# Causal attention with a gated residual: the gate, the residual sum and the normalisation are divided anew between the engines, and the last join of row maxima is a reduction

**Profile.** How to read it: one execution, slowest core, us unless ns; L and a number is a source line. 1 busy time by engine, 2 the same in 40 slices (tenths; PEclk the granted TensorE clock), 3 DMA queues, 4 the chain that set the end, 5 groups by cost and what they waited for, 6 DMA issues and landing times.

```text
span 1072.4 us, 31505 instructions
## 1 busy us (share of the span) xinstructions
PE 988.4 (92%) x11553; PEld 818.0 (76%) x11553; DVE 945.3 (88%) x2378; ACT 911.3 (85%) x1811; POOL 798.1 (74%) x1042
## 2 busy tenths in 40 slices
PE   3799998999999999999999999999999999999997
PEld 2478886877787877887777778787778787777776
DVE  5888998889899999899989899989989998988882
ACT  2579997888889888999888899988898988889885
POOL 1168887677778777788777788877777877777886
PEclk9899998999999999999999999999999999999997
DMA  4122220222111222111222212122211122221110
GB/s 104 40 46 48 44 41 14 44 43 44 35 30 44 44 44 43 31 35 24 44 44 63 44 22 44 24 44 44 44 35 31 25 43 44 44 43 32 34 24 6
DMA packets 24073, 42.29 MB, mean 39 GB/s; under 512 B 6752, under 2 KB 19824, under 8 KB 19824
## 3 DMA queue, kind: packets, MB, share of 16 engines
q1 hardware_dynamic: 23920, 40.28, 18.0%
HBM read 4.36 MB, written 2.10 MB: 6 GB/s over the span
## 4 chain that ended last, share of the span: by engine, by line
PE 61%; DVE 27%; issue 6%; POOL 3%; DMA 1%; SPq 1%; ACT 1%; POOLq 0%; DVEq 0%; ACTq 0%
PE bank L795 13%; PE bank L814 11%; PE bank L764 9%; PE bank L765 8%; DVE bank L571 7%; PE bank L849 5%; DVE mx L575 5%; PE bank L742 4%; DVE QB L642 4%; DVE mx L580 4%; PE bank L743 3%; PE bank L744 3%; POOL p_lo L425 2%; PE bank L843 2%; DVE KA L642 2%
## 5 line engine op out<-in xcount | busy, mean ns | idle before, releaser
L425 POOL TENSOR_TENSOR p_lo<-probs,p_hi 128x512 f16<-128x512 f32 (+1 forms) x640 | 671.3, 1072 | 12.4 <-ACT p_hi L467 1.7
L456 ACT ACTIVATE probs<-bank 128x512 f32<-128x512 f32 (+1 forms) x640 | 337.3, 553 | 52.9 <-PE bank L765 43.4
L467 ACT ACTIVATE p_hi<-probs 128x512 f16<-128x512 f32 (+1 forms) x640 | 350.8, 585 | 7.0 <-PE bank L795 5.7
L439 POOL TENSOR_SCALAR_AFFINE_SELECT probs<-probs 128x128 f32<-128x128 f32 (+1 forms) x384 | 127.9, 334 | 240.9 <-ACT probs L456 235.8
L795 PEld LDWEIGHTS bank<-V,p_hi 128*128 128x128 f16 x5120 | 251.7, 99 | 62.9 <-issue 41.0
L795 PE MATMUL bank<-V,p_hi 128*128 128x65 f16 (+1 forms) x5120 | 289.5, 195 | 2.1 <-POOL p_lo L425 2.1
L764 PE MATMUL bank<-QA,KA 128*128 128x512 f32 (+3 forms) x768 | 285.9, 381 | 1.2 <-ACT probs L456 0.6
L795 PE MATMUL bank<-V,p_lo 128*128 128x65 f16 x2560 | 274.1, 194 | 0.0
L571 DVE CUSTOM_DVE_ANT_0 bank<-bank,causal 128x128 f32<-128x128 f32 (+3 forms) x512 | 248.0, 498 | 25.1 <-PE bank L814 22.2
L765 PE MATMUL bank<-QB,KB 65*128 65x512 f32 (+3 forms) x768 | 265.1, 349 | 0.0
L814 PE MATMUL bank<-KA,QA 128*128 128x512 f32 (+3 forms) x768 | 232.0, 362 | 21.1 <-issue 6.8
(11 more groups left out here) (102 smaller groups left out, 1121.4 us busy)
## 6 DMA issues: line engine op xcount, KB each, us to landing
QA<-QA SPq DMA_DIRECT2D x32, 512.0 KB, 4.2
KB<-KA SPq DMA_DIRECT2D x32, 512.0 KB, 4.6
x_sb<-in_L_attn_x_dram SPq DMA_DIRECT2D x4, 512.0 KB, 6.3
out_dram<-out_sb SPq DMA_DIRECT2D x32, 64.0 KB, 4.4
QB<-neg_max SPq DMA_DIRECT2D x64, 4.0 KB
w_nat<-in_L_attn_Wq_dram SPq DMA_DIRECT2D x8, 64.0 KB, 2.6
w_nat<-in_L_attn_Wk_dram SPq DMA_DIRECT2D x8, 64.0 KB, 3.1
wv_all<-in_L_attn_Wv_dram SPq DMA_DIRECT2D x1, 512.0 KB, 5.5
```

The costliest lines, as they stand in the source:

```text
L425: inc(pool.tensor_tensor(out=p_lo[:, n % PART_SLOTS, P:P + cols], in0=probs[:, n % SLOTS, 0:cols], in1=p_hi[:, n % PART_SLOTS, P:P + cols] ...
L439: inc(pool.affine_select(out=diag, in_=diag, compare_op=ALU.is_ge, fill=0.0, base=0, pattern=[[0, len(segments)], [1, P]], channel_multipl ...
L456: inc(nc.scalar.activation(probs[:, n % SLOTS, 0:cols], score_ps[n % 2][:, 0:cols], ACT.Exp, scale=1.0 / SCALE), probs_ready)
L467: inc(nc.scalar.activation(p_hi[:, n % PART_SLOTS, P:P + cols], probs[:, n % SLOTS, 0:cols], ACT.Copy), p_hi_ready)
```

**Starting point.**

| | before |
|---|---|
| time, median of 3 (range) | 1074.2 us (1071.93 to 1074.37) |
| the profiled execution: its time, its span | 1074.12 us, 1072.4 us |
| mean granted TensorE clock | 0.983 |
| busy: PE, DVE, ACT, POOL | 92%, 88%, 85%, 74% |
| first 50 us: PE busy, DVE busy, POOL busy | 27.59 us, 34.93 us, 6.16 us |
| 200 to 900 us: PE busy, DVE busy | 663.83 us, 640.27 us |
| last 32 us: PE busy | 25.10 us |
| chain that ended last, by engine | PE 61%, DVE 27%, issue 6%, POOL 3% |
| DVE, small groups: lines 718, 726, 618 | 11.7 us, 10.1 us, 14.6 us |
| DVE, line 687, out_sb from PSUM | 9.3 us, mean 292 ns |

**Computes.**

```python
# x: (4, 1024, 128) f32; 16 heads of 64; Wq, Wk, Wv: (16, 64, 128)
xn = (x - mean(x)) / sqrt(var(x) + 1e-5)                 # over the last axis
q, k, v = einsum('bse,hde->bhsd', xn, W) + b             # three times
scores = where(causal, -inf, einsum('bhsd,bhtd->bhst', q, k) / 8)
att = softmax(scores) / 8
s = einsum('bhst,bhtd->bhsd', att, v).reshape(b, s, 1024) @ proj
w = simulate_quantize_int4(kernel)                       # 128 x 128
g = silu(xn @ w + bias + (xn @ a) @ b)
return x + s * g
```

**Modification.**

- The maxima of the two halves of the keys of rows 4 to 7 are written to adjacent columns of a new tile mx_half, and one reduce_max over the innermost axis writes four columns of mx; before, a tensor_tensor took the maximum of two groups of four columns of mx.
- The gate was y * max(y >= 0, exp(-abs(y))) / (1 + exp(-abs(y))), with two ACT steps and five DVE steps. It is now y / (1 + exp(-max(y, -87))): max on POOL, exp on ACT, + 1 on POOL, reciprocal on DVE, product on POOL. The scale v_unscale is applied in the product with the projection.
- The residual sum (out) and the normalisation (norm) are POOL steps.
- AT, V_AT and ONCE are new for all engines; the pieces and the tiles are the same.

```diff
-        mx = sb("mx", [P, 2, 12])
+        mx = sb("mx", [P, 2, T])
+        mx_half = sb("mx_half", [P, 2, 4, 2])
...
+        g_div = sb("g_div", [P, P])
+        g_low = sb("g_low", [P, P])
...
# POOL
+                elif kind == "g_low":
+
+                    wait(pool, g_y_ready, u, 1)
+                    wait(pool, g_exp_ready, u, 0)
+                    inc(pool.tensor_scalar(g_low[:, :], gate_sb[:, par, :], G_LOW, None, ALU.max), g_low_ready)
+                elif kind == "g_den":
+
+                    wait(pool, g_exp_ready, u, 1)
+                    wait(pool, g_div_ready, u, 0)
+                    inc(pool.tensor_scalar(g_den[:, :], g_exp[:, :], 1.0, None, ALU.add), g_den_ready)
+                elif kind == "g_silu":
+
+                    wait(pool, g_div_ready, u, 1)
+                    inc(pool.tensor_tensor(out=gate_sb[:, par, :], in0=gate_sb[:, par, :], in1=g_div[:, :], op=ALU.mult), gate_set)
+                elif kind == "out":
+
+                    wait(pool, gated, u, 1)
+                    inc(pool.tensor_tensor(out=out_sb[:, par, :], in0=out_sb[:, par, :], in1=x_sb[:, u % (2 * T), :],
+                                           op=ALU.add), out_ready)
+                elif kind == "norm":
+
+                    if n == 0:
+                        pool.wait_ge(s_x[0], 16)
+                    pool.wait_ge(s["rstd_done"], n + 1)
+                    for t in range(n * T, (n + 1) * T):
+                        pool.tensor_scalar(xn[:, t % T, :], x_sb[:, t % (2 * T), :], mv[:, t, 0:1], mv[:, t, 1:2],
+                                           ALU.subtract, ALU.mult).then_inc(s["xn_done"], 1)
# ACT
-                    wait(act, g_steps, u, 1)
-                    wait(act, gate_set, u, 0)
-                    inc(nc.scalar.activation(g_exp[:, :], gate_sb[:, par, :], ACT.Abs), g_abs_ready)
-                    wait(act, g_abs_ready, u, 1)
-                    inc(nc.scalar.activation(g_exp[:, :], g_exp[:, :], ACT.Exp, scale=-1.0), g_exp_ready)
+                    wait(act, g_low_ready, u, 1)
+                    wait(act, g_den_ready, u, 0)
+                    inc(nc.scalar.activation(g_exp[:, :], g_low[:, :], ACT.Exp, scale=-1.0), g_exp_ready)
# DVE
-                col = i if diagonal else T + i - 4
+                to = mx[:, h, i:i + 1] if i < 4 else mx_half[:, h, i - 4, int(diagonal):int(diagonal) + 1]
...
-                    inc(nc.vector.tensor_tensor(out=mx[:, h, 4:8], in0=mx[:, h, 4:8], in1=mx[:, h, 8:12], op=ALU.max),
-                        mx_ready)
+                    inc(nc.vector.reduce_max(mx[:, h, 4:8], mx_half[:, h, :, :], AX.X), mx_ready)
...
-                    inc(nc.vector.tensor_tensor(out=out_sb[:, par, :], in0=turn_bank(("proj", u, 0))[:, 0:E],
-                                                in1=gate_sb[:, par, :], op=ALU.mult), gated)
-                    wait(dve, gated, u, 1)
-                    inc(nc.vector.tensor_tensor(out=out_sb[:, par, :], in0=out_sb[:, par, :],
-                                                in1=x_sb[:, u % (2 * T), :], op=ALU.add),
-                        out_ready)
+                    inc(nc.vector.scalar_tensor_tensor(out=out_sb[:, par, :], in0=turn_bank(("proj", u, 0))[:, 0:E],
+                                                       scalar=v_unscale[:, 0:1], in1=gate_sb[:, par, :], op0=ALU.mult,
+                                                       op1=ALU.mult), gated)
...
-                elif kind == "silu":
-
-
-                    if n == 0:
-                        wait(dve, g_exp_ready, u, 1)
-                        inc(nc.vector.tensor_scalar(g_den[:, :], g_exp[:, :], 1.0, None, ALU.add), g_steps)
-                        wait(dve, g_steps, u, 2)
-                        inc(nc.vector.scalar_tensor_tensor(out=g_exp[:, :], in0=gate_sb[:, par, :], scalar=0.0, in1=g_exp[:, :],
-                                                           op0=ALU.is_ge, op1=ALU.max), g_steps)
-                    elif n == 1:
-                        inc(nc.vector.reciprocal(g_den[:, :], g_den[:, :]), g_steps)
-                    else:
-                        wait(dve, g_steps, u, 4)
-                        inc(nc.vector.tensor_tensor(out=gate_sb[:, par, :], in0=gate_sb[:, par, :], in1=g_exp[:, :], op=ALU.mult), g_steps)
-                        wait(dve, g_steps, u, 5)
-
-                        inc(nc.vector.scalar_tensor_tensor(out=gate_sb[:, par, :], in0=gate_sb[:, par, :], scalar=v_unscale[:, 0:1],
-                                                           in1=g_den[:, :], op0=ALU.mult, op1=ALU.mult), gate_set)
+                elif kind == "g_div":
+
+                    wait(dve, g_den_ready, u, 1)
+                    inc(nc.vector.reciprocal(g_div[:, :], g_den[:, :]), g_div_ready)
```

Of the order tables, the steps of the output tile and the start on DVE and POOL:

```diff
# AT, dve
-        "neg_max": (-4.49, 2.06),
-        "g_y": (14.77,),
-        "silu": (20.37, 21.69, 24.84),
-        "out": (25.88,),
+        "neg_max": (-5.05, 5.24),
+        "g_y": (22.1,),
+        "out": (27.41,),
+        "g_div": (24.74,),
# AT, pool
+        "g_low": (21.33,),
+        "g_den": (24.13,),
+        "g_silu": (27.55,),
+        "out": (30.94,),
# ONCE, dve
-    "dve": [(-48.84, "stats", 0, 0), (-35.74, "w", 0, 0), (-33.69, "norm", 0, 0), (-31.92, "v_bound", 0, 0),
+    "dve": [(-56.01, "stats", 0, 0), (-44.61, "w", 0, 0), (-53.34, "v_bound", 0, 0), (-29.97, "xT", 0, 0),
...
-        (5.75, "wv", 1, 0), (-39.74, "kmax", 0, 0), (7.63, "gk", 0, 0), (9.21, "gk", 0, 1),
+        (-10.08, "wv", 1, 0), (-35.35, "kmax", 0, 0), (5.83, "gk", 0, 0), (6.44, "gk", 0, 1),
# ONCE, pool
-    "pool": [(-14.14, "stats", 0, 0), (68.87, "stats", 0, 1), (225.66, "stats", 0, 2), (367.08, "stats", 0, 3)],
+    "pool": [(-32.77, "norm", 0, 0), (76.04, "norm", 0, 1), (226.93, "norm", 0, 2), (383.88, "norm", 0, 3),
+        (-64.79, "stats", 0, 0), (63.57, "stats", 0, 1), (222.42, "stats", 0, 2), (364.25, "stats", 0, 3)],
```

More of the change, by code:

```diff
@@ L44 @@
 GAIN = 32.0
+G_LOW = -87.0
 UNITS = B * HP
@@ L58 @@
     "pe": {
[L59 to L69, removed]
+        "score": (-0.66, 0.51, 1.36, 1.97, 2.61, 3.99, 4.69, 4.84, 7.28, 7.96, 10.88, 11.43, 12.4, 13.53, 14.41,
+            15.03, 15.38, 16.5, 17.39, 18),
+        "pv": (5.61, 6.33, 7.35, 8.86, 9.57, 11.52, 12.34, 12.76, 13, 14.57, 15.33, 15.94, 17.01, 18.94, 18.94,
+            21.39, 21.47, 21.47, 22.91, 22.91),
+        "max": (-9.99, -9.84, -8.71, -8.49, -7.37, -6.65, -6.65, -6.11, -5.47, -5.2, -5.02, -4.7, -3.66, -2.13,
+            -1.77, -1.25, 0.54, 1.26, 1.9, 2.05, 3.29, 4, 4.68, 4.81),
@@ L70 @@
+        "maxT": (-3.27, 7.71),
+        "qk": (-20.55, -16.97, -15.34, -10.49),
+        "zT": (18.27, 26.88),
+        "proj": (28.99,),
+        "gate": (21.66,),
     },
     "act": {
[L72 to L75, removed]
@@ L76 @@
-        "qk": (-17.88, -13.19, -12.61, -11.19),
-        "zT_copy": (20.22, 25.75),
-        "g_exp": (18.57,),
+        "score": (-0.72, 3.48, 3.48, 3.62, 4.6, 5.52, 6.36, 6.47, 7.85, 8.2, 9.72, 11.88, 11.88, 12.95, 14.83, 15.03,
+            15.32, 16, 17.84, 18.66),
+        "split": (3.55, 3.8, 4.14, 4.31, 5.42, 6.62, 8, 8.22, 8.46, 12.07, 12.2, 12.68, 12.68, 13.73, 15.03, 15.71,
+            17.44, 17.99, 19.23, 20.95),
+        "qk": (-20.19, -14.38, -12.75, -11.68),
+        "zT_copy": (18.41, 26.73),
@@ L79 @@
+        "g_exp": (24.69,),
     },
     "dve": {
[L81 to L84, removed]
-        "neg_max": (-4.49, 2.06),
-        "g_y": (14.77,),
-        "silu": (20.37, 21.69, 24.84),
-        "out": (25.88,),
+        "max": (-12.05, -11.95, -11.16, -11.01, -8.93, -8.53, -8.53, -8.41, -8.11, -7.58, -7.58, -7.13, -4.97, -2.87,
+            -2.03, -1.79, 0.14, 0.91, 1.23, 1.77, 2.99, 3.58, 3.75, 3.93),
@@ L89 @@
+        "qk_lo": (-18.96, -15.86, -13.58, -11.12),
+        "z": (4.56, 12.91, 15.5, 22.57),
+        "neg_max": (-5.05, 5.24),
+        "g_y": (22.1,),
+        "out": (27.41,),
+        "g_div": (24.74,),
     },
     "pool": {
[L91 to L94, removed]
+        "score": (-1.22, -0.65, -0.21, -0.03, 0.19, 4.86, 6.9, 7.4, 7.97, 10.01, 11.48, 11.78, 11.78, 11.99, 11.99,
+            12.01, 15.55, 15.74, 16.5, 17.56),
@@ L95 @@
+        "split": (0.61, 1.51, 1.51, 3.09, 6.48, 6.93, 8.73, 10.2, 11.01, 12, 12.57, 13.83, 13.83, 13.83, 15, 16.1,
+            16.62, 16.62, 18.68, 19.13),
+        "g_low": (21.33,),
+        "g_den": (24.13,),
+        "g_silu": (27.55,),
+        "out": (30.94,),
     },
     "sp": {
-        "qk": (-16.52, -16.52, -15.58, -10.75),
-        "neg_max": (2.64, 3.07),
-        "out": (30.18,),
+        "qk": (-47.55, -47.39, -37.63, -36.66),
+        "neg_max": (-31.33, -26.3),
+        "out": (24.49,),
@@ L104 @@
     "pe": {
-        "v": (8.55, 10.85),
+        "v": (4.89, 11.45),
     },
     "act": {
-        "v1": (8.3, 11.44),
+        "v1": (6.61, 9.81),
     },
     "dve": {
-        "v2": (6.18, 8.25),
+        "v2": (4.55, 10),
     },
@@ L115 @@
 ONCE = {
[14 rows of a table removed]
```

(48 more changed lines are left out.)

**After the run.** The edit saved 5.4% of the run time.

The kernel after takes 1014.92 us (median of 4 runs, 1014.84 to 1018.78), against 1074.28 us for the kernel before in the same comparison: a ratio of 0.9461, 95% interval 0.9435 to 0.9487. The change saves 59 us.

The account below looks back on a forecast made before the run. TensorE, tied to DVE, was taken as the bound; about 20 us from the join, 8 us of steady idle time and 3 us at the start sum to 31 us, so 1074 - 31 = 1043 us, range 1024 to 1062 us.

Parts of the forecast that it names:

- the join is held by POOL and would fall to 150 to 250 ns: DVE's four-column join of the maxima: waits for POOL at 687 ns; a one-input reduction saves about 0.45 us each.
- the DVE operations with both inputs in SBUF are all long: On DVE: operations with two SBUF inputs (1084, 991, 830 ns) wait for POOL, against 292 ns for line 687, reading PSUM.
- about 20 us of TensorE's waits: At TensorE's wait for the join, 25.5 us in 50 waits: the shorter join saves about 20 us.
- a floor of 988 + 32 = 1020 us: Whole kernel: near 988 us of busy TensorE plus some 32 us of ramp and tail, 1020 us at least.
- the operations taken off DVE bring 8 us more: Steady part: less DVE work removes 8 us of the remaining 16 us or so of TensorE idle time.
- DVE at about 785 us: DVE's busy time: loses 173 us, gets back some 12 us for the reduction, falls from 945 to about 785 us.
- the normalisation on POOL saves 3 us at the start: Start, where TensorE waits 10.1 us for normalised x: on POOL it no longer stands behind DVE's loads, about 3 us.
- POOL at 852 us: POOL's busy time: four steps a unit at 334 ns, 43 us, and normalisation, 11 us, raise 798 to about 852 us.
- The way to a slower kernel, POOL standing at its new steps: POOL waits for projection or gate, subtractions come late, TensorE stalls 1 us a unit net: about 1090 us; slower given 0.08.

**Why the prediction was wrong in size.**

The forecast was 1043 us, 31 us saved; measured were 1014.9 us, 59 us saved. The main cause of the measured outcome is the last join of the row maxima. As a tensor_tensor with two inputs in SBUF, of four columns, it waited until the instruction that POOL was executing had ended; as a one-input reduction it does not. With the join changed alone the kernel took 1014.0 us, against 1073.8 for the kernel before: 60 us, all of the gain.

- **That the join is held by POOL and would fall to 150 to 250 ns: right.** It fell from 687 to 162 ns on average. In the trace of before its minimum was 161 ns, its maximum 1132, and each of the 58 joins that were lengthened ended 15 to 24 ns behind a POOL instruction. The reading beside it, that the DVE operations with both inputs in SBUF are all long, was too simple: line 726 has two such inputs and took 316 ns on average, while line 548, a tensor_scalar with one, was held too and took 1099 ns.
- **That this is worth about 20 us of TensorE's waits: the term that was mis-sized, and the step that failed.** With the join changed alone the kernel got 60 us faster. I took what the list of waits puts down to the join, 25.5 us, for its price. But the join stands in what I read as a loop: the maxima go to TensorE's transpose and from there to the scores, TensorE's fixed list stops at the transpose, and what it does late comes late to DVE again. No run shows the loop itself; what the lateness costs is measured. With a plain 528 ns of DVE work put in front of the short join, the kernel took 1059.1 us; with the same work just behind it, 1021.7 us. The 37 us between are the price of 64 times half a microsecond of lateness (0.53 us x 64 = 34 us), in full, while the list of TensorE's waits in the slower of the two shows only 17 us at the transpose. Of the 60 us these two kernels bring back 45: 37 for the lateness and 8 for the added work as such. The other 14 or so stay open; the varying length of the hold is likely.
- **That TensorE's busy time is fixed and gives a floor of 988 + 32 = 1020 us: wrong.** The kernel after runs below it. The same 11553 matmuls counted 988.4 us before, 966.8 with the join changed alone and 969.0 after, at mean granted clocks of 0.981 to 0.985. The lengths of the single matmul records add up to 2854 us before and 2848 us with the join changed alone, so they did not get shorter but overlap more (the profile models their ends). The span of the profiled execution fell from 1072.4 to 1011.9 us with the join changed alone; 39 us of that are idle time of TensorE and 22 us busy time. As I read it, a wait costs the overlap around it too. In the steady part 5.2% of idle time became 1%, yet the matmuls per microsecond rose by 7%.
- **That the operations taken off DVE bring 8 us more: no measurable gain on top of the join.** The kernel with the join changed alone and the kernel with everything differ by 1 us (1014.0 and 1014.9); in both TensorE is busy for 99% of the time from 200 to 900 us, and I take this for the limit that ends the gain, though no run tests it. DVE's load was not the limit: 33 us of added DVE work off the path of the maxima cost 8 us. What the rest of the change brings is tolerance: with the old join put back into the kernel after it took 1032.1 us, 17 us more and not 60.
- **DVE at about 785 us: mis-sized.** It measured 820 us. The rows were added up as if they stood one behind the other. The lengths of all DVE instructions add up to 1089 us before and 930 us after, 160 us less, as the rows say; but neighbours overlap in the record, and the busy time fell by 125 us only.
- **That the normalisation on POOL saves 3 us at the start: no.** TensorE's wait for the normalised x went from 12.5 to 14.5 us. POOL takes 794 ns on average for one tile and DVE took 526.
- **POOL at 852 us: too low, without effect on the time.** It measured 873 us, since the moved steps took 456 to 535 ns each and not 334. "GPSIMD Engine Reference" of the Trainium skill, section "8. Key points", calls DVE about twice as fast for elementwise work; here the residual sum took 459 ns on POOL and 292 ns, its minimum, on DVE when it was not held, 1.6 times, and adding 1 in the gate took 535 ns on POOL and 216 ns at least on DVE, 2.5 times.
- **The way to a slower kernel, POOL standing at its new steps: real, and avoided by the new tables.** With the same operations in the old tables and the new POOL steps set in by hand, the kernel took 1237.9 us and POOL stood 280 us at three of those steps; in the kernel after it was idle for 36 us in front of all four. The time named for this way did not follow from its terms: 1 us in each of the 32 units gives 1074 + 32 = 1106 us, not 1090. The new tables with the old operations, whose missing places were set by hand, took 1090.5 us, so the order was no gain by itself.

**What to carry to other kernels.**

A short DVE operation that reads SBUF, on a path between engines, deserves a look at its minimum beside its mean: here 161 against 687 ns. Where the mean is several times the minimum and POOL is busy, look for a form that is not held. Here that was a reduction over operands laid side by side, 160 to 164 ns in all 64 cases; one input alone is no guarantee, as a one-input tensor_scalar took 1099 ns beside POOL and 226 ns without it. And price a late step by what its lateness costs the kernel, not by the wait that the profile puts down to it: half a microsecond of work in front of each hand-over cost 45 us, the same work behind it 8 us.

**What the runs showed of the hardware that I had not expected.**

The hold of DVE by POOL is of one instruction at most, here 971 ns for the join, and it goes by the moment at which the DVE instruction starts: the untouched residual sum took 1084 ns on average in the kernel before (median 1270), 385 ns with the join changed, and 796 ns with a fixed delay put in. With the join changed alone, the busy time of four untouched steps of DVE fell by 30 us in all (residual sum 34.7 to 12.3 us, three steps of the gate 26.6 to 13.8, 11.7 to 9.3 and 10.1 to 18.0), so busy time of held operations is no fixed cost that can be added up.
